# A two-block vision tower: VectorE's constants moved behind its pixel copies, nine identity products at the start, and a gate product over 80 rows

**Profile.** One profiled execution on the slowest core, in us unless ns is written; L12 is line 12 of the kernel. 1 busy time (PEld: TensorE's weight loads), 2 busy tenths in 40 slices (PEclk: granted clock), 3 DMA queues, 4 the chain that ended last, 5 costly groups with the idle time before them and its releaser, 6 DMA issues.

```text
span 442.2 us, 7376 instructions
## 1 busy us (share of the span) xinstructions
PE 414.3 (94%) x2913; PEld 340.6 (77%) x2913; DVE 246.7 (56%) x718; ACT 166.4 (38%) x264; POOL 51.7 (12%) x107
## 2 busy tenths in 40 slices
PE   8989998998789999999999899999999999998993
PEld 8958886785577859578646579988998899697683
DVE  2457565413487857768445464585558215467423
ACT  1236433624436444354311382353334311711420
POOL 7132011270000000000001130000000201204002
PEclk9999999999899999999999899999999999969899
DMA  8999200000297000000000993244221000000001
GB/s 203 257 219 235 53 3 1 1 0 19 77 288 183 0 2 0 1 0 1 1 1 12 270 278 89 87 125 126 64 63 54 2 0 1 0 4 0 1 1 36
DMA packets 28656, 30.51 MB, mean 69 GB/s; under 512 B 4867, under 2 KB 24073, under 8 KB 28622
## 3 DMA queue, kind: packets, MB, share of 16 engines
q1 hardware_dynamic: 28072, 29.82, 26.6%
q10 hardware_dynamic: 390, 0.22, 0.2%
q0 software_dynamic: 160, 0.01, 0.0%
HBM read 29.63 MB, written 0.39 MB: 68 GB/s over the span
## 4 chain that ended last, share of the span: by engine, by line
PE 78%; DVE 12%; issue 4%; ACT 3%; POOL 2%; DVEq 0%; POOLq 0%; ACTq 0%
PE ps L1363 71%; PE ps L1367 6%; DVE front L1023 2%; DVE front L1028 2%; DVE bn L882 1%; PE ps L1375 1%; ACT front L688 1%; ACT front L624 1%; POOL rstd L486 1%; DVE xn L897 1%; DVE mv L885 1%; DVE front L1042 1%; DVE front L1052 0%; DVE front L1087 0%; DVE wide L1235 0%
## 5 line engine op out<-in xcount | busy, mean ns | idle before, releaser
L1363 PE MATMUL ps<-front 64*64 64x64 f32 (+4 forms) x848 | 80.7, 269 | 6.2 <-ACT front L688 2.1
L1363 PEld LDWEIGHTS ps<-front 128*128 128x128 f32 (+1 forms) x848 | 73.2, 165 | 14.7 <-issue 4.5
L1363 PE MATMUL ps<-halves 128*128 128x512 f32 x330 | 80.9, 400 | 2.3 <-ACT halves L593 1.8
L1363 PEld LDWEIGHTS ps<-halves 128*128 128x128 f32 x330 | 61.5, 190 | 15.9 <-issue 2.0
L1363 PE MATMUL ps<-wide,front 128*128 128x192 f32 x432 | 72.0, 327 | 0.0
L1363 PEld LDWEIGHTS ps<-wide,front 128*128 128x128 f32 x432 | 70.3, 190 | 1.0 <-issue 0.5
L669 ACT ACTIVATE front<-ps,colc 128x512 f32<-128x512 f32 x60 | 40.1, 689 | 52.7 <-PE ps L1363 52.5
L1367 PE MATMUL ps<-ident,front 128*128 128x128 f32 (+1 forms) x192 | 27.6, 272 | 2.9 <-DVE front L1087 1.9
L485 POOL TENSOR_SCALAR rstd<-mv 128x2 f32<-128x2 f32 (+1 forms) x15 | 3.3, 218 | 227.1 <-DVE mv L885 227.1
L1367 PEld LDWEIGHTS ps<-ident,front 128*128 128x128 f32 (+1 forms) x192 | 21.5, 140 | 8.2 <-issue 4.2
L1183 DVE SCALAR_TENSOR_TENSOR xn<-ps,small,xn 128x192 f32<-128x192 f32 x28 | 9.8, 410 | 31.0 <-PE ps L1363 31.0
(11 more groups left out here) (255 smaller groups left out, 546.8 us busy)
## 6 DMA issues: line engine op xcount, KB each, us to landing
wide<-in_w SPq DMA_DIRECT2D x8, 576.0 KB, 4.7
wide<-in_w SPq DMA_DIRECT2D x8, 384.0 KB, 5.6
wide<-in_w SPq DMA_DIRECT2D x16, 192.0 KB, 6.1
front<-in_a2w SPq DMA_DIRECT2D x5, 576.0 KB
front<-in_a1w SPq DMA_DIRECT2D x5, 384.0 KB
front<-in_x SPq DMA_DIRECT2D x3, 512.0 KB, 7.5
front<-in_w_qkv SPq DMA_DIRECT2D x2, 576.0 KB, 7.1
front<-in_a1w SPq DMA_DIRECT2D x5, 192.0 KB
```

The costliest lines, as they stand in the source:

```text
L1363: return pe.matmul(o, l, r, start=start, stop=stop)
```

**Old kernel.**

| what | before |
|---|---|
| median of 3 runs | 443.72 us (442.05 to 443.74) |
| profiled execution, its own time | 443.94 us |
| its span | 442.2 us |
| mean granted TensorE clock | 0.979 of full speed |
| TensorE matmul busy | 414.3 us (94%) |
| VectorE, ScalarE, GpSimd busy | 246.7, 166.4, 51.7 us |
| the chain that ended last | TensorE 78%, VectorE 12%, waits without a visible cause 4% |

**Reference program.**

```python
xp = x.reshape(b, C, hp, P, wp, P).transpose(0, 2, 4, 3, 5, 1).reshape(b, hp * wp, P * P * C)
t = xp @ w_patch + b_patch            # the first product: needs the pixels turned
h = layernorm(t, g1, beta1)
...
# third attention, per token x (192 wide); Wg1 is 192x16, Wg2 is 16x192
q, k, v = silu(x @ Wq), silu(x @ Wk), silu(x @ Wv)
gate = sigmoid((x @ Wg1) @ Wg2)       # the gate product is the second one
t = t + (gate * decayed_attention(q, k, v)) @ Wo
```

**Patch.** VectorE's four instructions on constants move from ahead of the pixel copies to behind them, ahead of its wait for the patch bias. The first series of identity products has nine members instead of fourteen. The gate product contracts over 80 rows instead of 16: its 16 rows stood at 64 to 79 of both operands, and rows 0 to 63 are now taken in as well, set to zero by GpSimd in two new memsets, for which TensorE waits.

```diff
@@ gpsimd
             pool.wait_ge(s["ln_done"], 3 * NT)
+            link(pool.memset(wg2[0:DB], 0.0))
             tell(pool.memset(a1w[DB:P, :, 1, :], 0.0), "pad_made")
...
             tell(pool.memset(vbd3, 0.0), "zeros_made")
+            pool.wait_ge(s["h_mm"], NF * (EM + 1))
+            tell(pool.memset(g1T[0:DB], 0.0), "pad_made")
             norm()
@@ vector
-            dve.wait_ge(s["consts_made"], 1)
-            link(dve.tensor_scalar(par_i[:, :], par_i[:, :], 4, 1, ALU.logical_shift_right, ALU.bitwise_and))
-            link(dve.tensor_copy(parity[:, 1:2], par_i[:, :]))
-            link(dve.tensor_scalar(parity[:, 0:1], parity[:, 1:2], -1.0, 1.0, ALU.mult, ALU.add))
-            dve.tensor_scalar(dist[:, :], dist[:, :], 0.0, None, ALU.max).then_inc(s["dist_ready"], 1)
-
             for c in range(C):
                 pixels_in(c)
...
+            dve.wait_ge(s["consts_made"], 1)
+            link(dve.tensor_scalar(par_i[:, :], par_i[:, :], 4, 1, ALU.logical_shift_right, ALU.bitwise_and))
+            link(dve.tensor_copy(parity[:, 1:2], par_i[:, :]))
+            link(dve.tensor_scalar(parity[:, 0:1], parity[:, 1:2], -1.0, 1.0, ALU.mult, ALU.add))
+            dve.tensor_scalar(dist[:, :], dist[:, :], 0.0, None, ALU.max).then_inc(s["dist_ready"], 1)
             dve.wait_ge(s["bpatch_in"], 16)
@@ tensor
             pe.wait_ge(s["ident_made"], 1)
-            keep_busy(14, 3)
+            keep_busy(9, 3)
             turn_pixels(0)
...
             pe.wait_ge(s["gate1_done"], 1)
+            pe.wait_ge(s["pad_made"], 5)
             for c, (r0, n) in enumerate(CH):
-                ins = mm(ps[0:n, 6 + c, :], wg2[DB:DB + 16, r0:r0 + n], g1T[DB:DB + 16], True, True)
+                ins = mm(ps[0:n, 6 + c, :], wg2[0:DB + 16, r0:r0 + n], g1T[0:DB + 16], True, True)
             ins.then_inc(s["gate3_mm"], 1)
```

**After the run.** Change in run time: -0.78%.

The changed kernel takes 439.82 us (median of 6 runs, 439.02 to 440.81) against 443.7 us before (median of 6 runs); the ratio is 0.9922, with a 95% interval of 0.990 to 0.9945. The profiled execution took 440.81 us, its span is 439.1 us (442.2 before).

What follows compares the result with a forecast made beforehand. The prediction took the chain at the start to run through VectorE, with the gain capped by the landing of the pixels' second part. It summed 443.7 - 0.9 (start) - 0.1 (gate product) = 442.7 us, range 440.9 to 444.6 us.

Steps and rivals of the forecast that it cites:

- The gate product over 80 rows saves 0.1 us: Gate product: four records of 2.12 us would take 2.0 us over 80 rows, counted as 0.1 us saved.
- The start gains 0.9 us: Kernel start: first pixels turned 1.3 us earlier, gain capped at about 1.0 us by the second part's landing; counted 0.9 us.
- Fewer identity products and the idle microsecond may put off the quick pace: Kernel start: TensorE's quickening 4 us later, about 2 us more work, about 444.5 us; no chance of its own given.
- GpSimd's memsets cost nothing: The new memsets for the gate product were to fall into GpSimd's idle time, adding nothing.

**Why the prediction was wrong.**

The main cause of the measured 3.9 us is TensorE's granted clock. Before, a gate product over 16 rows (2.1 us) ran straight into scores over 32 rows (3.8 us at full speed), and from 389.3 us on the clock stood at 0.50 for 6.8 us, although TensorE was busy for 4.00 of the 4.00 us from 384 to 388 us and again from 388 to 392 us. With that product over 80 rows, 64 of them zeros, the clock stayed at 1.00 there, and the kernel with this one edit took 439.37 us against 443.77. With the edit's memsets and wait but 16 rows it took 443.92 us, and with the start's edits alone 444.25 us.

- The gate product over 80 rows saves 0.1 us: right for the product itself (2.12 to 2.02 us) and wrong as the sum of the edit, which gave 4.4 us. The step that failed is "more rows shouldn't lengthen it; I count 0.1 us saved". It priced the product by its own records and didn't ask what the product does to the clock of those behind it, a term that it left at nothing. The 96 score records fell from 5.24 to 3.79 us. The profile of before had it in the row of the granted clock: a 6 and an 8 among nines, in the slices from 387 and from 409 us. The stretch from the first gave 2.1 us and that from the second 1.7 us in the profiled executions of the kernels before and after.
- The start gains 0.9 us: not seen in the times. The pixels were there early (copied at 5.90 us instead of 7.08), and the copy did move ahead. With the start's edits alone the ratio was 1.0006 (0.9985 to 1.0028), and with fourteen instead of nine identity products in the changed kernel the time was 440.02 us against 439.82. The term was also sized too high: in the two profiles with the early copy and the quick pace the first patch sums came 0.7 and 0.5 us earlier. The second part of the pixels was copied from 9.92 us on in the first of them, not from 9.67. Behind the start, falls of the clock move, and each is larger than this gain: with the start's edits alone the clock fell at 25.6 us and sixteen records took 3.64 us instead of 2.02, while a fall near 116 us was missing; with fourteen products in the changed kernel it also fell at 107.0 us, where twelve records took 7.08 us instead of 5.39. Why the medians show no gain stays open.
- Fewer identity products and the idle microsecond may put off the quick pace (0.25 us a product instead of 0.42): this rival came true in the profiled execution of the changed kernel. The eight transposes and the twelve records behind them took 1.97 and 2.49 us instead of 1.09 and 1.50, 1.9 us more where the prediction had about 2, and the first patch sums came 1.0 us later. It isn't a property of nine products: in another execution with nine, the same twelve took 1.50 us.
- GpSimd's memsets cost nothing: right, 443.92 against 443.77 us.

The Trainium skill, "TensorE: Matmul & The Clock Gate", section "What's actually happening", has the lower clock come after idleness and the higher after activity. The trace agrees in part for the fall at 25.6 us with the start's edits alone, which came behind an idle stretch of 1.34 us; the kernel before has the same stretch and no fall. It does not agree for the third attention, where TensorE had no idle stretch ahead of the fall; there the measurement decides. The same section says that the point at which the clock first rises varies from run to run. The traces agree: with nine identity products the quick pace was there at 6.6 us in one execution and only at about 11 us in another.

What stays open: whether the second stretch, around 411 us, is spared because of the rows or because the falls ahead of it ended otherwise. Before and after, TensorE waits 1.65 us for VectorE there, and only before did the clock fall behind that wait. In the profile with the start's edits and 16 rows the clock was 1.00 there too, with its products 0.8 us later than before, so a 16-row product doesn't always bring it, and being early isn't needed. Nor is it shown how few rows or columns are too few, or whether rows that aren't zero would do the same. With the 16-row product moved one step ahead (443.49 us against 443.73), or with eight full identity products behind it (442.73 us against 443.73, with 2.05 us more work), the clock fell for 3.4 us instead of 6.8 in the profiled execution, from 392.5 us on, at the values or just ahead of them. The same scores and values behind the 80-row product brought no fall in three profiles, and what tells the cases apart isn't shown.

**What to carry to other kernels.**

Read the granted clock's row before pricing any edit on TensorE, and look up which products ran ahead of each dip: products over few rows can cost more in those behind them than in themselves. If such a product stands ahead of a chain of narrow ones, try its contraction with rows of zeros added; here 64 such rows cost nothing and gave 4.4 us. A gain of a microsecond at the start of a TensorE-bound kernel should be believed only over many executions, since a later fall of the clock can move with it and be worth more (1.7 us here).

**What the runs showed of the hardware.**

- The clock fell with TensorE busy all the time: 4.00 of 4.00 us busy from 384 to 388 us, then 0.50 from 389.3 us on, behind products over 16 and 32 rows. With the first of them over 80 rows, 64 of them zeros, the three profiles show 1.00.
- A low clock for 3.4 us cost 1.7 us where TensorE bound the chain: the 44 records at 409 us took 5.34 us against 3.65. Single executions of one kernel differ by such amounts: those of the kernel before lie mostly near 442.1, 443.8 and 445.5 us, at a mean granted clock of 0.982, 0.978 and 0.975.
- A product over 80 rows and 512 columns took as long as one over 16 rows (2.02 against 2.12 us for four records).
- At the start of the kernel before the same identity products took 0.42 us each until 7.5 us and 0.25 us from 8.75 us on, while the granted clock's row read 1.00 for both; there the pace of the products tells more than the row. The quick pace came between about 5 us (fourteen products, 28 records in 4.83 us) and about 11 us in the profiles.
